# Spare rows for empty slots: one set for all, or four sets in turn

## The edit

There are four sets of 128 spare rows, and a row without a token in slot k goes to set k modulo 4; a table of them comes in as a constant. `began`, from which `need` is made, no longer holds the slot's own number for empty slots: an empty slot waits, as other slots do, for the scatters of the slots before its expert's first one, and empty slots are counted to the last expert. The spare rows are first written in the attention stage, by one copy of 2 MB from the input behind the second tile's loads, in place of 512 KB at the start of routing; SyncE waits for it in front of the last tile's stores. Two vector operations of routing go, and one reduction is over 7 experts in place of 8.

```diff
-        self.number = sb("number", [P, NT + 1])
+        self.number = sb("number", [P, NT])
+        self.spares = sb("spares", [P, SG])
...
                 body(0, 0, first=True)
                 body(1, 1)
+                eng.dma_start(out_d[NT:NT + NB], x_d[0:NB]).then_inc(spare_out, 16)
                 with eng.Fori(1, NT // 2 - 1) as k:
                     for p in range(2):
                         body(2 * k + p, p)
                 body(NT - 2, 0)
                 body(NT - 1, 1, last=True)
+                eng.wait_ge(spare_out, 16)
                 eng.wait_ge(res_done, NT)
...
-        link(V.tensor_scalar(spare[:], IDX[:, 0:SG], 0.0, number[:, NT:NT + 1], ALU.is_equal, ALU.mult))
+        link(V.scalar_tensor_tensor(out=spare[:], in0=IDX[:, 0:SG], scalar=0.0, in1=constants.spares[:], op0=ALU.is_equal,
+                                    op1=ALU.mult))
         V.scalar_tensor_tensor(out=keep.dest[:], in0=IDX[:, 0:SG], scalar=-1.0, in1=spare[:], op0=ALU.add,
                                op1=ALU.add)
         eng.wait_ge(first_rows, 1)
-        link(V.tensor_tensor(last[:], ended[:, :, E - 1:E].rearrange("p s o -> p (s o)"), grid[:], ALU.mult))
         link(V.tensor_tensor(ended[:], ended[:], end.rearrange("p (o e) -> p o e", o=1).to_broadcast([P, SG, E]), ALU.mult))
-        link(V.tensor_reduce(began[:], ended[:], AX.X, ALU.max))
-        link(V.tensor_tensor(began[:], began[:], last[:], ALU.max))
+        link(V.tensor_reduce(began[:], ended[:, :, 0:E - 1], AX.X, ALU.max))
...
     def route_sync(eng):
-        eng.dma_start(spare_d, normed_d[0:P, 0:L]).then_inc(spare_out, 16)
...
-        eng.wait_ge(keep.spare_out, 16)
         eng.wait_ge(keep.tables_done, 1)
...
+        "spares": (TOKENS + 1 + np.arange(P)[:, None] + P * (np.arange(SG) % NB)).astype(np.float32),
...
-    out = nc.dram_tensor("out", (NT + 1, P, L), F32, kind="ExternalOutput").ap()
+    out = nc.dram_tensor("out", (NT + NB, P, L), F32, kind="ExternalOutput").ap()
```

More of the change, by code:

```diff
@@ L80, with __init__ @@
 class Constants:
-    def __init__(self, nc, ctx, g_xattn, g_ffn, ident, order, utri, ones, iota, grid, number):
+    def __init__(self, nc, ctx, g_xattn, g_ffn, ident, order, utri, ones, iota, grid, number, spares):
         sb = lambda n, s: ctx.enter_context(nc.sbuf_tensor("const_" + n, s, F32))
@@ L89, in __init__, with attend @@
         self.grid = sb("grid", [P, SG])
-        self.number = sb("number", [P, NT + 1])
+        self.number = sb("number", [P, NT])
+        self.spares = sb("spares", [P, SG])
         self.first = [(self.ident, ident), (self.g_xattn, g_xattn)]
         self.later = [(self.g_ffn, g_ffn), (self.order, order), (self.utri, utri), (self.ones, ones), (self.iota, iota),
-                      (self.grid, grid), (self.number, number)]
-def attend(nc, logits, constants, x_d, c_d, k_d, dskip_d, ag_d, w_d, khi_d, klo_d, kshi_d, kslo_d, out_d, normed_d, whi_d, wlo_d):
+                      (self.grid, grid), (self.number, number), (self.spares, spares)]
+def attend(nc, logits, constants, spare_out, x_d, c_d, k_d, dskip_d, ag_d, w_d, khi_d, klo_d, kshi_d, kslo_d, out_d, normed_d, whi_d, wlo_d):
     ctx = ExitStack()
@@ L786, in __init__ @@
         self.token, self.dest = sb("token", [P, SG], U32), sb("dest", [P, SG], U32)
-        self.spare_out, self.tables_done = ctx.enter_context(nc.semaphore("spare_out")), ctx.enter_context(nc.semaphore("tables_done"))
+        self.tables_done = ctx.enter_context(nc.semaphore("tables_done"))
         self.need = sb("need", [P, NB, SG], mybir.dt.int32)
@@ L844, in gather, with route_tokens @@
             .then_inc(self.landed[k % NB], 16)
-def route_tokens(nc, ctx, keep, weights, rows, logits, constants, normed_d, whi_d, wlo_d, bhi_d, blo_d, weight_d, spare_d):
+def route_tokens(nc, ctx, keep, weights, rows, logits, constants, normed_d, whi_d, wlo_d, bhi_d, blo_d, weight_d):
     sb = lambda n, s, dt=F32: ctx.enter_context(nc.sbuf_tensor(n, s, dt))
@@ L872, in route_tokens @@
     expert, spare = sb("expert", [P, SG]), sb("spare", [P, SG])
-    began, last, shift = sb("began", [P, SG]), sb("last", [P, SG]), sb("shift", [P, NB, SG])
+    began, shift = sb("began", [P, SG]), sb("shift", [P, NB, SG])
     need_i = sb("need_i", [P, NB, SG], I32)
@@ L888, in route_tokens @@
     idx_done = sem("idx_done")
-    weight_out, spare_out = sem("weight_out"), keep.spare_out
+    weight_out = sem("weight_out")
     at = {}
@@ L1335, in experts_on_slots, with build @@
     return slots_sync, slots_gpsimd, slots_scalar, slots_vector, slots_tensor
-def build(nc, x, c, k, dskip, g1, g2, ident, ag, w, order, utri, ones, iota, grid, number, out):
+def build(nc, x, c, k, dskip, g1, g2, ident, ag, w, order, utri, ones, iota, grid, number, spares, out):
     dram = lambda n, s: nc.dram_tensor(n, s, F32).ap()
@@ L1346, in build @@
         logits = ctx.enter_context(nc.sbuf_tensor("logits", [P, NT, E], F32))
-        constants = Constants(nc, ctx, g1, g2, ident, order, utri, ones, iota, grid, number)
-        attend(nc, logits, constants, x, c, k, dskip, ag, w, khi, klo, kshi, kslo, out, normed, whi, wlo)
+        constants = Constants(nc, ctx, g1, g2, ident, order, utri, ones, iota, grid, number, spares)
+        spare_out = ctx.enter_context(nc.semaphore("spare_out"))
+        attend(nc, logits, constants, spare_out, x, c, k, dskip, ag, w, khi, klo, kshi, kslo, out, normed, whi, wlo)
         normed = normed.rearrange("t p l -> (t p) l")
@@ L1352, in build @@
             route = route_tokens(nc, route_ctx, keep, weights, rows, logits, constants, normed, whi, wlo, bhi, blo,
-                                 normed.rearrange("(t p) l -> p t l", p=P)[:, :, L:RW], out[NT])
+                                 normed.rearrange("(t p) l -> p t l", p=P)[:, :, L:RW])
         slots = experts_on_slots(nc, ctx, keep, constants, weights, rows, whi, wlo, bhi, blo, normed,
@@ L1417 @@
         "grid": np.ascontiguousarray(np.broadcast_to(np.arange(SG, dtype=np.float32), (P, SG))),
-        "number": np.ascontiguousarray(np.arange(1, TOKENS + P + 1, dtype=np.float32).reshape(NT + 1, P).T),
+        "number": np.ascontiguousarray(np.arange(1, TOKENS + 1, dtype=np.float32).reshape(NT, P).T),
+        "spares": (TOKENS + 1 + np.arange(P)[:, None] + P * (np.arange(SG) % NB)).astype(np.float32),
     }
```

## What the kernel has to compute

```python
x = x + tanh(g_xattn[0]) * xattn(ctx, ctx, layernorm(x), ssm_kernel, D, 8)
x = x + tanh(g_ffn[0]) * ffn(layernorm(x), ...)

def ffn(x, G, gate_w, up_w, down_w, lora_A, lora_B):
    scores = softmax(einsum('bsh,he->bse', x, G))
    value, indices = top_k(scores, 2)
    w = einsum('bsk,bske->bse', value, one_hot(indices, 8))
    gated = silu(einsum('bsh,efh->bsef', x, gate_w)) * einsum('bsh,efh->bsef', x, up_w)
    out = einsum('bsef,bse,ehf->bsh', gated, w, down_w)
    lr = einsum('bsh,erh->bser', x, lora_A)
    return out + einsum('bser,bse,ehr->bsh', lr, w, lora_B)
```

## Baseline

| | us |
|---|---|
| median of 3 runs | 1497.64 |
| the profiled execution's own time | 1494.09 |
| its span | 1492.3 |
| PE (TensorE) busy in it | 1432.7 |
| POOL (GpSimd) busy in it | 1117.9 |
| DVE (VectorE) busy in it | 1152.5 |
| ACT (ScalarE) busy in it | 775.3 |

### Profiler output for the unedited kernel

One profiled execution on the slowest core, in us unless ns is written; L12 is line 12 of the kernel. 1 busy time (PEld: TensorE's weight loads), 2 busy tenths in 40 slices (PEclk: granted clock), 3 DMA queues, 4 the chain that ended last, 5 costly groups with the idle time before them and its releaser, 6 DMA issues. The chain is left out here.

```text
span 1492.3 us, 34506 instructions
## 1 busy us (share of the span) xinstructions
PE 1432.7 (96%) x10676; PEld 1383.5 (93%) x10677; DVE 1152.5 (77%) x1922; ACT 775.3 (52%) x1359; POOL 1117.9 (75%) x985
## 2 busy tenths in 40 slices
PE   3999999999999999999999999989899999999994
PEld 3999999999999999999999999989899999999994
DVE  3999999999999999999999999968444454444442
ACT  5656665666566656675666566510333433443341
POOL 6998999899989998999899989615355555555552
PEclk9999999999999999999999999999999999999997
DMA  6666776777676767676767676536589999999984
GB/s 203 202 223 214 225 217 220 218 220 218 218 223 215 218 219 224 213 212 225 216 222 215 222 212 226 178 131 169 135 193 250 259 249 234 251 270 223 228 176 72
DMA packets 114345, 315.49 MB, mean 211 GB/s; under 512 B 25152, under 2 KB 25664, under 8 KB 114304
## 3 DMA queue, kind: packets, MB, share of 16 engines
q1 hardware_dynamic: 93728, 239.96, 51.8%
q0 software_dynamic: 20576, 75.04, 22.6%
HBM read 215.66 MB, written 100.86 MB: 212 GB/s over the span
## 5 line engine op out<-in xcount | busy, mean ns | idle before, releaser
L542 DVE TENSOR_REDUCE oT<-z 128x128 f32<-128x1280 f32 x256 | 380.5, 1486 | 8.9
L643 PE MATMUL Y<-kvhi,t_hi 128*128 128x288 f32 x1280 | 382.8, 299 | 0.0
L644 PE MATMUL Y<-kvlo,t_hi 128*128 128x288 f32 x1280 | 377.9, 295 | 0.0
L645 PE MATMUL Y<-kvhi,t_lo 128*128 128x288 f32 x1280 | 377.3, 295 | 0.0
L315 POOL TENSOR_TENSOR kvlo<-kv,kvhi 128x1152 fp32r<-128x1152 f32 x128 | 341.0, 2689 | 0.0
L298 POOL TENSOR_TENSOR kv<-cT 128x768 f32<-128x768 f32 x128 | 238.5, 1864 | 8.6 <-DMA cT<-in_c 8.6
L643 PEld LDWEIGHTS Y<-kvhi,t_hi 128*128 128x128 f32 x1280 | 240.9, 188 | 0.6
L644 PEld LDWEIGHTS Y<-kvlo,t_hi 128*128 128x128 f32 x1280 | 241.1, 188 | 0.0
L645 PEld LDWEIGHTS Y<-kvhi,t_lo 128*128 128x128 f32 x1280 | 241.0, 188 | 0.0
L525 DVE TENSOR_TENSOR z<-Y,qT 128x512 f32<-128x512 f32 x256 | 176.9, 691 | 28.9 <-PE Y L645 17.0
L1264 PE MATMUL GU<-wt_hi,xu_hi 128*128 x568 | 170.4, 300 | 0.0
(11 more groups left out here) (178 smaller groups left out, 3339.1 us busy)
## 6 DMA issues: line engine op xcount, KB each, us to landing
cT<-in_c SPq DMA_DIRECT2D x32, 768.0 KB, 8.1
t_hi<-khi SPq DMA_DIRECT2D x64, 384.0 KB, 3.8
t_lo<-klo SPq DMA_DIRECT2D x64, 384.0 KB, 5.1
u_hi<-kshi SPq DMA_DIRECT2D x64, 320.0 KB, 5.9
u_lo<-kslo SPq DMA_DIRECT2D x64, 320.0 KB, 6.9
x_nat<-in_x SPq DMA_DIRECT2D x32, 512.0 KB, 4.2
out<-x_new SPq DMA_DIRECT2D x32, 512.0 KB, 4.9
normed<-n SPq DMA_DIRECT2D x32, 512.0 KB, 7.6
```

The costliest lines, as they stand in the source:

```text
L542: nc.vector.tensor_reduce(oT[p][:, 2 * r:2 * r + 2, h * IB:(h + 1) * IB], view(z[s][:], [[ZC, 2], [2, IB], [2 * IB, ZS], [1, 2]]), AX.XY, ...
L643: nc.tensor.matmul(out, w_hi[:, w], m_hi[:, c, :], start=start, stop=False)
L644: nc.tensor.matmul(out, w_hi[:, w], m_lo[:, c, :], start=False, stop=False)
L645: return nc.tensor.matmul(out, w_lo[:, w], m_hi[:, c, :], start=False, stop=stop)
```

## Timing with the edit

Change in run time: -0.29%.

The changed kernel takes 1493.39 us (median of 19 runs, 1489.88 to 1497.9), the kernel before 1497.64 us (19 runs, 1494.8 to 1500.26). The ratio is 0.9971, 95% interval 0.9962 to 0.998: 4.25 us faster, by the interval 3.0 to 5.7 us. The time lies in the forecast range of 1489.8 to 1494.2 us, but the gain is about two thirds of the 6.1 us that were forecast. The profiled execution took 1491.89 us, its span is 1490.1 us.

What follows compares the result with a forecast made beforehand. It took the kernel as bound by TensorE's work per slot up to about 1473 us, then by GpSimd's scatters in a row. 1497.6 - 6.1 + 0.5 - 0.5 gave 1491.5 us, range 1489.8 to 1494.2.

Steps and rivals of the forecast that it cites:

- this term, 6.1 us: At the kernel's end, the last scatter goes once its `made` is there, near 1475.3 us: 6.1 us sooner.
- The overlap of two scatters: At the kernel's end, two scatters overlap for a while, for which half a microsecond was added.
- The tables: In routing, a vector operation of 0.29 us and a smaller one go: about half a microsecond back.
- The copy: In attention, 2 MB takes some 15 us from about 83 us on, mostly gone before it can hurt: nothing taken.
- The feared way to the other side: In attention, copy and loads behind it delay windows 15 us, TensorE stalls some 7 us: 1498 us; chance of slower 0.03.

## Afterwards

### Why the prediction was right in its direction and short in one term

**The cause of the gain.** The change is 4.25 us faster (1497.64 to 1493.39 us) because the scatters of the empty slots at the end no longer wait for one another. In the trace the last scatter is issued 1.52 us after the start of `made`, the last slot's result; before it was 7.62 us. That is 6.10 us less, and the tail behind it is 10.8 us in both. With the old rule of waiting put back, and all else of the change kept, the four sets of spare rows too, the kernel took 1500.92 us, 0.29% slower than the kernel before (1496.33 us beside it), with 7.50 us at that place again. The prediction took this term, 6.1 us, from the end of the trace before; it held.

**The overlap of two scatters.** The last two scatters are now in flight together for a while. Half a microsecond was set aside for that; it measured nothing, as the tail of 10.8 us shows.

**The tables.** Half a microsecond was expected from the two vector operations less. The time from `token`, routing's table of row numbers, to the experts' first transposes fell from 7.96 to 7.29 us. It was 7.27 to 7.29 us in all three profiled kernels with the new rule of waiting and 7.95 to 7.97 us in the three with the old one, so these 0.7 us are real.

**The copy: the step that failed.** The prediction said that the 2 MB copy in attention would be mostly gone before it can hurt, and took nothing for it; it cost 3 us. Its length was near (some 15 us expected, 12.8 us measured), but its harm was looked for in the wrong place, at the loads of the convolution's kernel windows issued at 97.18 us. Ahead of them two other loads stand behind the copy in SyncE's queue, `cT` for GpSimd and `x_nat` for ScalarE. `cT`, issued 1 us after the copy, landed after 14.4 us in place of 8.0; some 3 us were to spare, and GpSimd waited 4.05 us. `x_nat`, issued 7 us after the copy, landed after 9.6 us in place of 3.7, and ScalarE waited 4.16 us. GpSimd's next step but one, the difference `diff`, needs both, and started at 104.70 us in place of 99.99; ScalarE's part came last, by 0.58 us. Attention came out 3 us later, and with TensorE busy in 99% of the time from 130 to 955 us (819.96 of 825 us) these were not made up.

Added alone to the kernel before, the copy made it 0.27% slower (1500.68 us against 1496.33) with the same two waits (4.45 and 4.66 us). Issued right behind `cT`, it left `cT` in time (8.5 us) and `x_nat` still late (8.7 us), and attention got back only 1.15 us, about what `x_nat` gained. Cut into 32 pieces, one per tile, it cost attention nothing, and the whole kernel took 1488.59 us. That the loads behind the copy are late and the load ahead of it is not agrees with the Trainium skill, "DMA: Bandwidth & Descriptors", section "Queues, rings and completion order", by which a DMA engine takes a ring's descriptors in order.

**The sum.** -6.1 for the scatters, -0.7 for the tables and +3.0 for the copy give -3.8 us, inside the measured 3.0 to 5.7 us. The forecast of 1491.5 us was 1.9 us too low: the copy's 3.0 us were left out, and 0.7 us of that were covered by the overlap that cost nothing and by tables that gave a little more, which leaves 2.3 us by these terms. That the time still lies in the range is in part luck, as with the copy's 3.0 us alone the forecast would have been 1494.5 us, above its upper end of 1494.2. The feared way to the other side, a stall of some 7 us at the windows (1498 us), did not come; the loss that came was a smaller one, at other loads.

**What stays open.** The two profiled executions differ by only 2.2 us of span. Some 2.5 us in favour of the kernel before come from TensorE's clock in the 60 unused products that warm it up at the start of routing (7.45 us before, 10.11 us after), and 1.4 us the other way from the clock in the experts' first products. The warm-up had a stretch at 1.2 GHz in all four profiled kernels without the old 512 KB copy at routing's start (8.88 to 10.11 us) and in neither of the two with it (7.44 and 7.45 us), with the same 2.77 us of idle time ahead in all six. Whether the change makes the lower clock likelier can't be told from one trace of each. The measured times need no such term: the kernel with the copy in pieces, whose profile shows the lower clock too, is 6.0 to 10.3 us faster than the kernel before, and -6.1 - 0.7 = -6.8 us lies inside that. No run issued the copy from another engine, so it is not shown whether the loads would have been spared there.

### What to carry to other kernels

A row of accesses that only share a dummy target can be freed by giving the dummies places in turn; what it gains is read from the end of the trace, as the time from the last result to the last issue. When a transfer is moved out of one stage into another, look at every load that is issued while it is in flight, with its landing time and what it has to spare, not only at the next large one. A transfer with no deadline is better cut in pieces, one per step of a loop, where one burst stands ahead of loads with little to spare: here that was worth the whole 3 us. And when two loads are late at once, to bring one of them in time gains no more than the other leaves, 1.15 us here.

### What the runs showed that was not expected

A copy of 2 MB from DRAM to DRAM took 12.8 us, and the two loads issued behind it on the same queue took some 6 us longer, while 64 KB per tile, 32 times over, left every interval of attention as it was. Moving the copy behind `cT` took GpSimd's whole wait of 4.05 us away and gained only 1.15 us: ScalarE's wait for `x_nat`, 4.16 us, had run beside it and only fell to 3.07 us.

TensorE's granted clock in the same 60 warm-up products, after the same 2.77 us of idle time, was full in two profiled executions (7.44 and 7.45 us) and fell to 1.2 GHz for a part of them in four (8.88 to 10.11 us). So a single pair of profiled executions can differ by over 2 us in a stretch of products that a change leaves as they are. Whether the 512 KB copy that the change takes away at that place has a part in it was not tested.
